# One-hot picks dealt part by part over the pairs of a field-interaction kernel

**Profile.** The page is one execution under the profiler, slowest core; times in us unless marked ns, Lnnn a source line. Parts: engine busy times, 40 slices in busy tenths (PEclk is TensorE's granted clock), DMA queues, the critical chain, the costliest instruction groups (busy, mean ns, idle before and its releaser), DMA issues.

```text
span 625.4 us, 10944 instructions
## 1 busy us (share of the span) xinstructions
PE 587.6 (94%) x4600; PEld 169.8 (27%) x4600; DVE 535.3 (86%) x524; ACT 184.2 (29%) x155; POOL 433.0 (69%) x453
## 2 busy tenths in 40 slices
PE   2779887999999989999999999999999999999977
PEld 1222222223222222222322232222222222223223
DVE  5879777899999975799999997799999997789971
ACT  3207250033706601055721731054720101000011
POOL 6777777777777777777777777777777777774000
PEclk9989889899999996999999999999999999999997
DMA  7790100001020110001010110000000001010000
GB/s 224 198 298 15 47 14 15 13 14 48 15 49 14 44 19 13 15 14 48 15 47 16 14 49 14 15 14 14 15 15 15 15 14 15 14 15 9 1 1 0
DMA packets 20337, 22.51 MB, mean 36 GB/s; under 512 B 9264, under 2 KB 17408, under 8 KB 20032
## 3 DMA queue, kind: packets, MB, share of 16 engines
q0 software_dynamic: 14368, 7.42, 8.1%
q1 hardware_dynamic: 5792, 14.29, 7.4%
q10 hardware_dynamic: 128, 0.11, 0.1%
HBM read 21.82 MB, written 0.06 MB: 35 GB/s over the span
## 4 chain that ended last, share of the span: by engine, by line
POOL 62%; issue 20%; PE 16%; DVE 1%; DMA 1%; ACT 0%; SPq 0%; DVEq 0%
POOL x_rows L262 62%; PE t_ps L604 6%; PE h_ps L619 6%; PE t_ps L718 1%; PE side_ps L653 1%; PE t_ps L609 1%; PE side_ps L650 0%; DVE u L465 0%; DMA x_rows<-in_table,index 0%; PE t_ps L709 0%; DMA base<-in_base_rows 0%; ACT z_last L376 0%; DVE ln_rstd L476 0%; DVE hid L564 0%; ACT h_sums L358 0%
## 5 line engine op out<-in xcount | busy, mean ns | idle before, releaser
L262 POOL DMA_INDIRECT x_rows<-in_table,index x448 | 432.0, 964 | 137.8 <-issue 136.3
L465 DVE TENSOR_TENSOR u<-t_ps,x_cols 128x1024 f32<-128x1024 f32 x400 | 464.1, 1213 | 46.5 <-PE t_ps L604 44.7
L604 PE MATMUL t_ps<-x_cols,w_sb 32*128 32x512 f32 x1440 | 237.4, 652 | 7.5 <-DVE u L465 6.6
L619 PE MATMUL h_ps<-u,dw 128*16 128x512 f32 x1600 | 216.7, 606 | 0.0
L604 PEld LDWEIGHTS t_ps<-x_cols,w_sb 32*128 32x128 f32 x1440 | 76.2, 186 | 173.2 <-issue 100.8
L589 PE MATMUL side_ps<-hot,parts 128*32 128x512 bf16 x1152 | 81.0, 397 | 14.4 <-DVE hot L502 13.6
L346 ACT ACTIVATE hot<-wide,iota_sb 128x2048 bf16<-128x2048 f16 x36 | 71.8, 1995 | 59.8 <-PE side_ps L589 57.8
L349 ACT ACTIVATE hot<-hot 128x2048 bf16<-128x2048 bf16 x36 | 68.8, 1910 | 1.1
L619 PEld LDWEIGHTS h_ps<-u,dw 128*16 128x16 f32 x1600 | 36.9, 96 | 108.4 <-issue 72.7
L589 PEld LDWEIGHTS side_ps<-hot,parts 128*32 128x32 bf16 x1152 | 24.0, 98 | 90.8 <-issue 54.8
L609 PE MATMUL t_ps<-x_cols,w_sb 64*128 64x512 f32 x160 | 41.5, 629 | 7.6 <-DVE u L465 7.5
(11 more groups left out here) (47 smaller groups left out, 67.1 us busy)
## 6 DMA issues: line engine op xcount, KB each, us to landing
x_rows<-in_table,index POOLq DMA_INDIRECT x448, 2.4
wide<-wide_scratch SPq DMA_DIRECT2D x12, 512.0 KB
x_rows<-in_pick_tables SPq DMA_DIRECT2D x3, 512.0 KB, 6.3
dw<-in_dense_w SPq DMA_DIRECT2D x4, 336.0 KB
w_sb<-in_w_pairs SPq DMA_DIRECT2D x1, 1216.0 KB
w_sb<-in_w_pairs SPq DMA_DIRECT2D x1, 960.0 KB, 15.3
w_sb<-in_w_pairs SPq DMA_DIRECT2D x1, 704.0 KB, 8.9
w_sb<-in_w SPq DMA_DIRECT2D x1, 512.0 KB
```

The costliest lines, as they stand in the source:

```text
L262: pool.indirect_dma_start(x_rows[:, ring_of(c, s), n, :], None, table, bass.IndirectOffsetOnAxis(ap=index[:, j, c, n:n + 1], axis=0),).the ...
L465: nc.vector.tensor_tensor(u[:, n % U_RING], t_ps[:, n % T_RING], x_cols[:, g:g + 1, :].to_broadcast([128, 2, CB]), ALU.mult).then_inc(u_ok, 1)
L604: last = nc.tensor.matmul(t_ps[:, n % T_RING, i, :], w_sb[rows, at:at + ROW], x_cols[rows, x_of(c, a), :], start=True, stop=True)
L619: last = nc.tensor.matmul(h_ps[32 * r:32 * r + DENSE, :], dw[:, 4 * p + r, :], u[:, n % U_RING, i, :], start=p == 0, stop=p == NP - 1)
```

**Timings so far.**

| what | value |
|---|---|
| time, median of three (lowest to highest) | 625.92 us (625.84 to 626.43) |
| profiled execution: its time, and the span of its profile | 627.2 us, 625.4 us |
| TensorE matmuls | 587.6 us busy (94% of the span) |
| VectorE | 535.3 us busy (86%) |
| GpSimd (gathers) | 433.0 us busy (69%) |
| ScalarE | 184.2 us busy (29%) |
| idle of VectorE before `multiply` (L465) | 46.5 us, 44.7 of it ended by `products` (L604) |
| TensorE picks (L589) | 1152 matmuls, 81.0 us busy |
| second ScalarE step of a one-hot block (L349) | 36 times, 1910 ns each |
| 340 to 500 us, a closing-layer pair: idle of VectorE before `multiply` | 0.75 us in most |
| granted TensorE clock, 234 to 312 us and 312 to 390 us | 0.93 and 1.00 |

**Computes.**

```python
# ids: 2048 x 40; tables of 1,000 to 125,000 rows of 32; W: 780 x 32 x 32; dense_w: 780 x 16
e = stack([tbl_f[ids[:, f]] for f in range(40)], axis=1)        # 2048 x 40 x 32
xi, xj = e[:, idx_i, :], e[:, idx_j, :]                          # all 780 pairs of fields
t = einsum('bpe,pef->bpf', xi, W)
p = einsum('bpf,bpf->bp', t, xj)
h = p @ dense_w + dense_b                                        # 2048 x 16
z = layernorm(h) * gamma + beta                                  # eps 1e-3
h = relu(concat([z, dense_ctx], axis=1) @ W_top1 + b_top1)       # 512
h = relu(h @ W_top2 + b_top2)                                    # 256
y = h @ W_top3
```

**Modification.** A block's three parts are no longer issued together. Each of 33 pairs (5 to 16, 29 to 39, 40 to 49) gets two or three parts of 4 matmuls, in order, so a block may begin in one pair and end in the next. Before, 24 pairs (6 to 9 and 11 to 14, 30 to 33 and 35 to 38, 40 to 43 and 45 to 48) had a whole block each. The number of matmuls and of one-hot blocks is the same. The closing layers move by one pair, to pairs 17 to 28; the last of them, `layer3`, stays at pair 28, where now the last quarter of `layer2` is too. One-hot blocks are still asked for two (ScalarE) and three (VectorE) pairs ahead of the pair in which their first part stands.

```diff
-PICK_AT = {p: [(g, v)] for g, at in enumerate((6, 30, 40)) for v, p in enumerate([*range(at, at + 4), *range(at + 5, at + 9)])}
+PICK_SHARES = ((5, (2,) * 12), (29, (2, 2, 2, 2, 2, 3, 2, 2, 2, 2, 3)), (40, (2, 3, 2, 3, 2, 3, 2, 3, 2, 2)))
+PICK_AT = {}
+for _g, (_first, _shares) in enumerate(PICK_SHARES):
+    for _n, _share in enumerate(_shares):
+        PICK_AT[_first + _n] = [(_g, n // PARTS, n % PARTS) for n in range(sum(_shares[:_n]), sum(_shares[:_n + 1]))]
-MLP_PLACES = ((3,), (4,), (16,), (17,), (18,), (19,), (20, 21, 22, 23), (24, 25, 26, 27), (28,))
+MLP_PLACES = ((3,), (4,), (17,), (18,), (19,), (20,), (21, 22, 23, 24), (25, 26, 27, 28), (28,))
...
-            def pick(c, g, v):
-                if v == 0:
+            def pick_part(c, g, v, part):
+                if (v, part) == (0, 0):
                     side_free(("pick", c, g))
                 n = block_no(c, g, v)
-                if by_vector(c, v):
+                if part == 0 and by_vector(c, v):
                     pe.wait_ge(hot_dve, hots_made(c, g, v, True))
-                else:
+                elif part == 0:
                     pe.wait_ge(hot_act, hots_made(c, g, v, False))
+                for r in range(SLOTS):
+                    at = (PICK_V[g] * r + v) * EMB
+                    last = nc.tensor.matmul(side_ps[r * EMB:(r + 1) * EMB, :], parts[g][:, part, at:at + EMB],
+                                            hot[:, n % HOT_RING, r, :], start=v == 0 and part == 0,
+                                            stop=v == PICK_V[g] - 1 and part == PARTS - 1)
+                if part == PARTS - 1:
+                    last.then_inc(hot_used, 1)
...
-                    for g, v in picks_at(c, p):
-                        pick(c + 1, g, v)
+                    for g, v, part in picks_at(c, p):
+                        pick_part(c + 1, g, v, part)
```

More of the change, by code:

```diff
@@ L127, in side_uses @@
                 out += [("mlp", c - 1, n) for n, places in enumerate(MLP_PLACES) if places[0] == p]
-            out += [("pick", c + 1, g) for g, v in picks_at(c, p) if v == 0]
+            out += [("pick", c + 1, g) for g, v, part in picks_at(c, p) if (v, part) == (0, 0)]
     return out
@@ L429, in _ @@
                                 mlp_step(c - 1, n, side_ps[:, :])
-                    for g, v in picks_at(c, p):
-                        if v == PICK_V[g] - 1:
+                    for g, v, part in picks_at(c, p):
+                        if (v, part) == (PICK_V[g] - 1, PARTS - 1):
                             cols_out(c + 1, g)
-                    for g, v in picks_at(c, p + HOT_LEAD):
-                        if not by_vector(c + 1, v):
+                    for g, v, part in picks_at(c, p + HOT_LEAD):
+                        if part == 0 and not by_vector(c + 1, v):
                             hots(c + 1, g, v)
@@ L544, in _ @@
                             cols(c + 1, s)
-                    for g, v in picks_at(c, p + HOT_LEAD + 1):
-                        if by_vector(c + 1, v):
+                    for g, v, part in picks_at(c, p + HOT_LEAD + 1):
+                        if part == 0 and by_vector(c + 1, v):
                             hots(c + 1, g, v)
@@ L576, in side_free, with pick @@
                         pe.wait_ge(mlp_act, mlp_no(c, n))
-            def pick(c, g, v):
-                if v == 0:
+            def pick_part(c, g, v, part):
+                if (v, part) == (0, 0):
                     side_free(("pick", c, g))
                 n = block_no(c, g, v)
-                if by_vector(c, v):
+                if part == 0 and by_vector(c, v):
                     pe.wait_ge(hot_dve, hots_made(c, g, v, True))
-                else:
+                elif part == 0:
                     pe.wait_ge(hot_act, hots_made(c, g, v, False))
-                for part in range(PARTS):
[L587 to L592, removed]
+                for r in range(SLOTS):
[5 more added lines that the diff above has]
+                    last.then_inc(hot_used, 1)
+            def pick(c, g, v):
+                for part in range(PARTS):
+                    pick_part(c, g, v, part)
             def products(c, p, half):
```

**Forecast.** The prediction took the slower of TensorE and VectorE to bound each stretch: 9 us of idle saved, less 3 us waiting in pair 28 and 1 to 2 us for ScalarE and the bank, net 4 to 5 us faster: 621.5 us, range 614 to 628.

**Outcome.** The kernel needs nearly the same time, 0.49% more.

The changed kernel takes 629.36 us (median of 17 runs, 626.85 to 632.64), the kernel before in the same rounds 626.31 us (17 runs, 625.28 to 628.53): a ratio of 1.0049, with a 95% interval of 1.0033 to 1.0065. It is slower by 3 us where 4 to 5 us less were forecast, and outside the range of 614 to 628 us. Its profiled execution took 630.53 us, with a span of 628.7 us (before: 627.2 and 625.4).

The account below looks back on a forecast made before the run.

Parts of the forecast that it names:

- the time is a sum, stretch by stretch, of the slower of TensorE and VectorE: Whole kernel: TensorE and VectorE nearly matched, only a ring of three halves between them, so the slower sets each stretch.
- each chunk's net gain of 1 us or more: Chunks with picks: 3 us of idle saved in each, less about 1 us waiting in pair 28 and other small losses.
- six idle times of 0.5 us per chunk, 3 us: VectorE idle in pick stretches of three chunks: most expected to go, 3 us a chunk, 9 us in all.
- The levelling of the pairs: Pairs with two parts: TensorE about 2.5 us, VectorE 2.3 us plus a one-hot in every third pair, 2.5 us.
- layer3 must wait for layer2's eviction in pair 28: Pair 28: TensorE waits for ScalarE's 0.69 us eviction and hand-over, about 1 us in each of three chunks, 3 us.
- let the clock widen the range: Middle stretches: TensorE's clock, 0.93 in one and 1.00 in the next, may fall elsewhere; no separate size given.
- The rival that was named: Three group starts in three chunks: ScalarE's odd block late, 1.2 us each, 11 us, about 630 us; slower given 0.20.
- the 1 to 2 us that the sum had for it: Bank changing hands one bare pair sooner, and ScalarE's first odd block due a pair sooner: 1 to 2 us in all.

**Why the prediction was wrong.**

- **The main cause.** The kernel is slower (629.36 us against 626.31) because the closing layers of the last chunk moved: one pair later, with layer3 in the same pair as the last quarter of layer2. With those places put back in the last chunk alone and the picks still dealt, the kernel took 626.57 us against 626.36 us (ratio 1.0005, 0.9994 to 1.0017). With those places alone moved in the last chunk and the picks left whole, it took 628.39 us (1.0049, 1.0027 to 1.0072), by the ratio as much as the whole change (1.0049), by the medians 2.0 of its 3.05 us.
- **The step that failed: that the time is a sum, stretch by stretch, of the slower of TensorE and VectorE, so that each chunk's net gain of 1 us or more comes off the time.** A third engine sets when the last chunk goes on. GpSimd needs 1.27 us for a gather and 20 us for a group of 16 in both kernels, and in chunk 3 VectorE waited for it, until 533.20 us before and 532.17 us after. The page of before had it: 62% of the chain that ended last was GpSimd's gathers. What chunks 0 to 2 gain only makes the waits longer, and what they lose is hidden as long as it is less than VectorE's waits for gathers in chunk 3, 1.03 and 2.62 us before. With dealt picks and the old places in the last chunk, the profile stood 1 us behind the kernel before at chunk 3's reciprocal (491.05 against 490.07 us) and still left the wait at 532.79 us, 0.4 us ahead of it.
- **The gain was mis-sized.** The prediction gave six idle times of 0.5 us per chunk, 3 us. In chunk 2 VectorE's listed idle outside the closing layers fell from 4.3 to 2.3 us (1.18 to 0.30 us in the first stretch of picks, 3.11 to 1.96 us from pair 29 on). The levelling of the pairs was right, 2.47 us a pair with two parts, but the waits became shorter (0.30 us in place of 0.51) and did not vanish, and one of 0.96 us is left where the last picks of the chunk end. In chunk 0, which has picks and no closing layers, the gain stands alone. From its last gather wait to the reciprocal of chunk 1, with two of the three groups of picks, the kernel took 95.14 us in place of 95.44: 0.3 us, where the forecast makes it about 2. The other profiles do not part dealt from whole picks there (94.88 to 95.92 us against 95.10 and 96.05 us).
- **The loss was mis-sized.** The prediction saw that layer3 must wait for layer2's eviction in pair 28, and gave about 1 us a chunk. TensorE's wait was 0.87 us, but the pair also has the last quarter of layer2 and layer3's own matmuls, and VectorE stood idle 2.14 us behind it, where a closing-layer pair else leaves it 0.75 us. In chunk 2 the idle in the closing layers rose from 7.0 to 8.9 us, 1.9 us. So a whole chunk took 139.78 us where it had taken 139.41: gain and loss cancel there.
- **Where they don't cancel.** The last chunk has closing layers and no picks, so it has the loss alone, behind the last gather wait, where nothing hides it: 76.00 us to the last reciprocal in place of 74.00 with the places alone moved. In the profiles 1.4 us of it is the clash in pair 28 and 0.6 us the shift: with layer3 in pair 29 the stretch took 74.62 us. The times do not confirm this split, for that kernel took 628.18 us, hardly less than the 628.39 us with the clash. The shift costs because one more pair with a layer2 step then stands behind the wait: six in place of five.
- **What is left of the 3 us is TensorE's clock, less firmly.** In the profile of the changed kernel a fall behind the gather wait (0.76 granted from 533 to 537 us) took 1.6 us (77.60 against 76.00 us). In the tail, behind the last reciprocal, the clock was granted 0.50 from 615 to 620 us against 0.87 before, and the last layer2 took 9.82 us in place of 9.07, another 0.75 us. That profiled execution was itself 1.2 us above the median, and with the picks left whole the same places cost 2.0 us without a fall behind the wait, so how much of the clock's part belongs to the change is open. The prediction had let the clock widen the range; it had no sign for it.
- **The rival that was named, ScalarE's first odd one-hot block coming late at each group start, was nearly absent.** TensorE waited for ScalarE's blocks 1.1 us in all, twice, not 11 us; the 1 to 2 us that the sum had for it were about right.
- **Free of the last two chunks' gathers, the dealing shows no gain either.** With those left out, whole picks took 621.67 us and dealt ones 624.02 us, the last chunk's places being the old ones in both. So the gather wait alone does not explain why the gain is missing: in chunk 2, where no gather waits, gain and loss cancel (139.28 us whole, 139.40 us dealt). Whether the dealing costs time there is not shown; the two intervals touch.

**What to carry to other kernels.**

Before summing gains engine by engine, find the last wait for something that runs at its own pace, here a gather stream of 1.27 us an instruction: what is gained ahead of that wait is lost in it, and what is made worse behind it is paid. Look for the copy of a schedule that has the cost without the benefit: a last chunk that keeps a moved side job, but none of the work for which it was moved. A change of places for two jobs is best tried one job at a time and one chunk at a time.

**What the runs showed of the hardware.**

The profiled gather instruction took 961 ns on GpSimd and landed 2.4 us (median) after issue, with the DMA engines busy 12% of the time from 300 to 500 us; the stream is paced by GpSimd, not by what it moves. The Trainium skill, in Perfetto Trace Analysis under "DMA Instruction — SWDGE (GPSIMD)", says that the end which the profiler shows for such an instruction is when descriptors have been generated, not when the data has moved. The trace agrees: the landing is 1.4 us behind the mean length of the instruction.

A short wait may be followed by a fall of the clock that costs more than the wait. TensorE's wait of 0.92 us at 533 us was followed by a fall to the lower of its two clock levels (1.2 in place of 2.4 GHz; 0.50 granted from 535.5 to 538 us) that took 1.6 us. It is no sure thing: 0.68 us at the same place in the kernel before was followed by none, and neither were waits of 1.29, 1.38 and 1.61 us in the kernel with whole picks and the new places in its last chunk. Both kernels with layer3 in pair 28 of the last chunk together with layer2 spread further upward (to 632.64 us with dealt and 633.49 us with whole picks) than those with the old places (628.53 us) or with layer3 in pair 29 (628.94 us) and the kernel before (629.29 us). But without the late gathers two of ten runs with the old places came to 628.43 and 628.92 us over a median of 624.02 us. What decides whether the clock falls was not settled.
